# Expert pairs of a mixture-of-experts layer: the sixteen middle pairs written out instead of looped over

**Profile.** The page is one execution under the profiler, slowest core; times in us unless marked ns, Lnnn a source line. Parts: engine busy times, 40 slices in busy tenths (PEclk is TensorE's granted clock), DMA queues, the critical chain, the costliest instruction groups (busy, mean ns, idle before and its releaser), DMA issues.

```text
span 785.4 us, 27833 instructions
## 1 busy us (share of the span) xinstructions
PE 661.6 (84%) x11802; PEld 394.6 (50%) x11802; DVE 591.7 (75%) x1006; ACT 446.5 (57%) x927; POOL 477.3 (61%) x308
## 2 busy tenths in 40 slices
PE   6538999999977989899999989898987169999857
PEld 2524655566654545454544545454546045555547
DVE  7993444443699999999999999999999944435425
ACT  2401554452789889889897989877614004444420
POOL 3004665540148998989899998999950035555520
PEclk8858999999999899999999999999998579999979
DMA  8997999727283250525225250522019978997438
GB/s 272 399 332 216 342 324 303 230 84 275 93 207 81 59 137 21 134 45 137 58 72 123 58 136 13 132 57 58 4 30 393 357 208 311 315 327 248 152 129 315
DMA packets 87061, 141.07 MB, mean 180 GB/s; under 512 B 9443, under 2 KB 34669, under 8 KB 85664
## 3 DMA queue, kind: packets, MB, share of 16 engines
q1 hardware_dynamic: 82528, 126.99, 52.6%
q0 software_dynamic: 4416, 12.39, 4.3%
HBM read 112.02 MB, written 27.57 MB: 178 GB/s over the span
## 4 chain that ended last, share of the span: by engine, by line
PE 58%; DVE 21%; ACT 6%; issue 5%; DMA 4%; another core or an unknown queue 3%; SPq 1%; POOL 0%; DVEq 0%; ACTq 0%; POOLq 0%
PE ps L925 13%; DVE BIG L1303 9%; PE ps L574 7%; PE ps L547 7%; PE ps L949 5%; PE ps L557 4%; PE ps L601 3%; DMA BIG<-y_dram 2%; PE ps L869 2%; PE ps L971 2%; PE ps L894 2%; PE ps L942 2%; ACT BIG L1173 2%; PE ps L537 2%
## 5 line engine op out<-in xcount | busy, mean ns | idle before, releaser
L1385 POOL TENSOR_TENSOR BIG<-BIG,R 128x1024 f32<-128x1024 f32 x127 | 299.7, 2388 | 26.1 <-DVE BIG L1303 25.9
L1303 DVE TENSOR_TENSOR_SCAN BIG<-BIG,ps 128x1024 f32<-128x1024 f32 x128 | 285.7, 2271 | 5.9 <-PE ps L925 4.8
L925 PE MATMUL ps<-BIG,stack 64*32 64x128 f32 x8192 | 151.7, 277 | 30.7 <-DVE BIG L1303 26.8
L925 PEld LDWEIGHTS ps<-BIG,stack 64*32 64x32 f32 x8192 | 116.1, 107 | 109.2 <-DVE BIG L1303 76.7
L771 POOL DMA_INDIRECT R<-xn_dram,tok_idx x64 | 65.1, 1018 | 90.7 <-DVE row_idx L704 70.9
L782 POOL DMA_INDIRECT y_dram<-BIG,row_idx x64 | 64.6, 1010 | 80.6 <-DVE BIG L728 34.9
L1173 ACT ACTIVATE BIG<-R,An 128x510 f32<-128x510 f32 x128 | 84.3, 710 | 5.9 <-DVE BIG L1303 5.8
L1173 ACT ACTIVATE BIG<-BIG,An 128x510 f32<-128x510 f32 x128 | 83.8, 709 | 0.2
L728 DVE COPY BIG<-ps 128x128 f32<-128x128 f32 x64 | 18.4, 288 | 86.1 <-remote 53.0
L413 ACT ACTIVATE BIG<-ps 128x128 f32<-128x128 f32 x64 | 16.9, 265 | 112.0 <-PE ps L537 75.1
L419 ACT ACTIVATE BIG<-BIG 128x512 f32<-128x512 f32 x64 | 40.2, 628 | 70.8 <-DVE BIG L720 62.0
(11 more groups left out here) (185 smaller groups left out, 957.2 us busy)
## 6 DMA issues: line engine op xcount, KB each, us to landing
BIG<-in_L_ffn_w SPq DMA_DIRECT2D x120, 512.0 KB
y_dram<-zeros SPq DMA_DIRECT2D x6, 2048.0 KB
BIG<-y_dram SPq DMA_DIRECT2D x18, 512.0 KB, 8.9
BIG<-dt_dram SPq DMA_DIRECT2D x32, 256.0 KB, 4.8
R<-c_dram SPq DMA_DIRECT2D x32, 256.0 KB, 4.6
R<-dt_dram SPq DMA_DIRECT2D x32, 256.0 KB, 4.8
xn_dram<-R POOLq DMA_DIRECT2D x2, 2048.0 KB, 11.0
dt_dram<-state_more SPq DMA_DIRECT2D x16, 256.0 KB, 2.1
```

The costliest lines, as they stand in the source:

```text
L925: last = nc.tensor.matmul(ps[CW * slot:CW * slot + CW, 2 * (st % 2) + b, :] .rearrange("p (g k s) -> p k g s", g=2, k=4)[:, k], dT[q % 2][ ...
L1303: nc.vector.tensor_tensor_scan(state[st % 3], dA[:, st % 6].rearrange("p b g t -> p (b g t)"), ps[:, u:u + 2, :].rearrange("p b n -> p (b ...
L1385: nc.gpsimd.tensor_tensor(prod[st % RP], state[st % 3].rearrange("p (b g t) -> p b g t", b=2, g=2), Cf[q % 2][:, 2 * gp:2 * gp + 2].rearra ...
```

**Timings so far.**

- executions without a profile: 776.72, 771.78, 768.99 us, median 771.78
- the profiled execution, span from first to last instruction: 785.4 us
- mean granted TensorE clock: 0.942
- TensorE matmuls (PE): 661.6 us busy, 84%, 11,802 instructions
- TensorE weight loads (PEld): 394.6 us busy, 50%
- VectorE (DVE): 591.7 us busy, 75%
- ScalarE (ACT): 446.5 us busy, 57%
- GpSimd (POOL): 477.3 us busy, 61%
- all DMA: 141.07 MB, mean 180 GB/s

**Task.**

```python
def ffn(x, gate_w, gate_b, w1, b1, w2, b2):        # E=64, C=64, D=128, H=512, K=3
    xf = x.reshape(-1, D)
    top_l, top_i = top_k(xf @ gate_w + gate_b, K)
    gates = softmax(top_l)
    ...                                            # pos: place of a token in its expert
    buf = zeros((E, C, D)).at[fe, pos].set(xf[tok], mode='drop')
    h = gelu(einsum('ecd,edh->ech', buf, w1) + b1[:, None, :])
    y = einsum('ech,ehd->ecd', h, w2) + b2[:, None, :]
    rows = y[fe, minimum(pos, C - 1)] * (fg * valid)[:, None]
    return zeros_like(xf).at[tok].add(rows)

x = x + 0.5 * ffn(layernorm(x), ...)
x = x + state_space(layernorm(x), ...)
x = x + 0.5 * ffn(layernorm(x), ...)
```

**Patch.** In `pipeline`, the first round written out, the loop over the middle rounds and the last round written out become one Python loop over all rounds. Each round number is then a Python integer; semaphore counts and addresses are constants in all pairs, and no loop is left in the programs of the four engines that call `pipeline`.

```diff
@@ def pipeline(e, ring, rounds, stages, start=0):
             def one(r):
                 for s in range(ring):
                     for lead, do in stages:
                         j, slot, rr = ring * r + s + lead, (s + lead) % ring, r + (s + lead) // ring
                         if type(r) is int and not 0 <= j < ring * rounds:
                             continue
                         do(j, slot, rr)
-            one(start)
-            with e.Fori(start + 1, rounds - 1) as r:
+            for r in range(start, rounds):
                 one(r)
-            one(rounds - 1)
```

**Estimate beforehand.** The prediction took TensorE to bound the expert pairs, with 11.0 us of loop excess over both layers. It counted on winning 6 us: 771.8 - 6 = about 766 us, range 758 to 775 us.

**Outcome.** The edit hardly moved the run time (+0.42%).

| | before | after |
|---|---|---|
| median | 772.39 us (20 executions, 768.61 to 778.10) | 777.29 us (20 executions, 771.76 to 781.78) |
| ratio | | 1.0042, 95% interval 1.0024 to 1.0060 |
| traced execution, span | 785.4 us | 776.7 us (own time 778.43 us) |
| executed instructions | 27,833 | 27,553 |
| packets of 16 KB on the large instruction queue (q8) | 90 | 93 |

The written-out kernel is slower by 0.4% by the ratio, a small difference but clear of the measurement. The ratio and the medians do not say quite the same: 1.0042 is the median of the twenty ratios of an execution after to the execution before of the same place in the order, while the two medians lie 4.90 us apart, which is 0.63%.

The account below looks back on a forecast made before the run.

Parts of the forecast that it names:

- TensorE sets the pace of the pairs, 3.14 us each: Straight code before the first expert layer's loop: w2 products start 3.14 us apart without gap; sixteen pairs 50.3 us.
- The looped pairs take 56.5 and 55.1 us, 11.0 us more than they need, and 6 us of that can be won: Looped pairs 8 to 23, both expert layers: excess 6.2 and 4.8 us over straight pace; 6 us counted as gain.
- within 1%: Whole kernel's time: chance 0.51 of staying within 1%, against 0.34 for faster and 0.15 for slower by over 1%.
- The gaps come from register arithmetic that makes the instruction streams longer: Half-microsecond gaps inside looped pairs' sixteen matmuls: registers computed for semaphore counts and addresses; written out, they should mostly go.
- At a faster pace the weights have less lead, with DMA already at 295 GB/s: Expert pairs: DMA already moves 295 GB/s through the loop, one reason not all 11.0 us would be won.
- What is gained or lost in the pairs comes through to the end: Both expert layers: TensorE is on the path to the end, so its gain should come through, 6 us of 11.
- The strongest way to the other side: late instruction code, 783 us: Straight pairs fetch code behind busy DMA; some eight gaps per layer grow 0.5 to 1.2 us, adding 11 us; slower 0.15.

**Why the prediction was wrong.**

The main cause of the measured outcome has two parts. Writing out the pairs saves nothing, because TensorE already went through the looped pairs back to back, at 3.14 us a pair (50.30 us for sixteen, looped or written out, in both expert layers). And it moves the ends of the blocks of 256 instructions (16 KB) in which TensorE's code arrives. In the state-space layer that follows, TensorE feeds each of VectorE's 128 scans with a burst of 64 short products, and the next block now comes late inside these bursts more often: seven gaps of 10.8 us in all in a trace of the kernel after, three of 1.5 us in a second trace of the looped kernel.

That it is the block ends was tested with the filler matmuls ahead of the state-space layer, whose result nobody reads, by splitting them into more and smaller ones with the same columns in all. With every pair written out and 62 instructions more among the fillers, which puts the block ends back to where the looped kernel has them, the ratio to the kernel before was 0.9993 (0.9973 to 1.0013). With the loop kept and 192 instructions more, which puts them where the written-out kernel has them, it was 1.0041 (1.0014 to 1.0068). The change itself measured 1.0042 (1.0024 to 1.0060), and 1.0028 (1.0006 to 1.0051) when it was run again.

The steps of the prediction, one by one:

- *TensorE sets the pace of the pairs, 3.14 us each.* Right. It is the pace in the seven traces taken after the first, and the first has it too between its delays.
- *The looped pairs take 56.5 and 55.1 us, 11.0 us more than they need, and 6 us of that can be won.* This is the step that failed. The numbers were read rightly, but from an execution of 785.4 us span, 13.6 us above the median of the times beside it. The page and the times disagreed, and the 11 us of gaps were most of the disagreement: they were what made that execution slow, not what the kernel spends. A second trace of the same kernel (span 771.2 us) has 50.30 us for the sixteen pairs. Of the 6 us to be gained, none was there. The cause of that one slow execution stays open. The forecast took its gain from one execution and subtracted it from the median of others, which did not contain the loss. That the time stayed within 1%, which the prediction held likeliest, is therefore luck as far as its mechanism goes.
- *The gaps come from register arithmetic that makes the instruction streams longer.* Wrong. The second trace of the looped kernel has the same register operations (14 fused and 52 others among TensorE's 24,043 executed instructions) and no gap. The first trace could have told as well: where TensorE resumes at 111.70 us after a gap of 0.43 us, VectorE and ScalarE resume within 0.11 us of it, VectorE after 4.03 us, and two pairs of straight code in the second layer start 4.61 us apart instead of 3.14. The gaps inside the sixteen matmuls of a pair were also less than was put on them: the profile shows six in the first layer and four in the second, not some eight in each, with 4.5 us of the 11.0 us in all.
- *At a faster pace the weights have less lead, with DMA already at 295 GB/s.* It did not matter: DMA moved 333 GB/s in the written-out pairs, against 325 GB/s in the looped pairs of the second trace, with the same pace.
- *What is gained or lost in the pairs comes through to the end.* Not tested, as nothing was gained.
- *The strongest way to the other side: late instruction code, 783 us.* The side and the kind were right, place and size were not. The straight pairs themselves never wait for code: there is no gap in them, although one packet of 16 KB arrives about every 13 us. The code is late in the state-space layer, which the change does not touch, and costs 1 to 5 us, not 11: the medians are 4.9 and 2.3 us above the kernel before in the two runs of the change, 3.1 us with the loop kept and the block ends moved, and 1.3 us with the first expert layer alone written out, where the interval of the ratio, 0.9996 to 1.0038, includes 1.

How sure this is. That the time follows the place of the block ends and not the loop rests on two opposite runs, one of each sign, and on gaps that sit, within one instruction, at one place in every 256 in every trace and move as calculated. The intervals of the written-out kernel with and without its code moved (0.9973 to 1.0013, and 1.0006 to 1.0051) overlap a little, as each is taken against the kernel before; the two compared directly, in the same job, are 1.0035 apart (1.0012 to 1.0058). The looped kernel's interval with its code moved is clear of 1. Three things are not shown. One is why block ends in one place leave one to four gaps in a trace (0.3 to 1.8 us each) and in the other seven to nine (0.3 to 2.8 us each). Another is how the gaps add up to the median: in single traces 7.6 to 10.8 us of gaps stand against 1 to 5 us of time, so much of them is hidden. The third is what disturbed the first trace of the kernel before.

**What to carry to other kernels.**

Hold the span of the traced execution against the times of the others before reading gaps from it: where it is 13 us longer, gaps of 11 us are perhaps only that execution's, and a second trace settles it. A loop whose limiting engine already runs back to back has nothing to give; compare its iterations with straight code of the same work. And any change in the length of one engine's code shifts where its instruction blocks end in everything behind it, which was worth 0.3 to 0.4% here, as much as the whole measured effect of the change; before a small change is called good or bad, move the code by some filler instructions and see whether the verdict stays.

**What the runs showed of the hardware.**

- In the state-space layer, inside the bursts of 64 weight loads and matmuls that feed a scan, TensorE's stream stalled only at one place in every 256 instructions. In the kernel after all seven gaps over 0.25 us inside the bursts are at position 195 or 196 modulo 256, 0.30 to 2.80 us long, and the 16 KB packet before each started 2.6 to 3.1 us before it ended. The Trainium skill, Runtime: NRT & Kernel Launch, section Instruction fetch mechanics, calls the cost of crossing a block boundary "mostly hidden". The traces agree for the expert pairs, where no crossing shows, and by count for the bursts, where 57 of 64 crossings show no gap; but the seven others sum to 10.8 us in that trace (8.0 us in a second one), and part of that reached the measured time.
- A loop of 8 pairs on TensorE, about 60 instructions a pair, jumped back without a gap: the pairs before and after the jump are 3.14 us apart in the second trace of the looped kernel. The same section of the Trainium skill, Runtime: NRT & Kernel Launch, Instruction fetch mechanics, says that a taken branch whose target lies outside the current two blocks stalls the engine, and that kernels prefer full unrolling for it. No stall shows here. No large instruction packet started in either trace while the second round ran: none between 118.7 and 160.8 us in the first, none between 116.0 and 153.6 us in the second. So the loop's code must still have been in the engine.
